# Mixture of experts: eight places for expert weights instead of four, and one register record for each pack of rows

### What does this kernel compute?

```python
# T = 64 * 164 tokens, E = 64 experts, H = 128, F = 512, TOP_K = 2
C = CAP_FACTOR * (T * TOP_K // E)                     # 656 places for each expert
probs = softmax(x2 @ wr)
gate_v, gate_i = top_k(probs, TOP_K)
gate_v = gate_v / sum(gate_v)
ef, gf = gate_i.reshape(-1), gate_v.reshape(-1)
pos = place of each choice among those of its expert
keep = pos < C
buf = zeros((E, C, H)).at[ef, posc].add(tok)
h = gelu(einsum('ech,ehf->ecf', buf, w1) + b1[:, None, :])
y = einsum('ecf,efh->ech', h, w2) + b2[:, None, :]
ys = y[ef, posc] * (gf * keep)[:, None]
return x + ys.reshape(T, TOP_K, H).sum(axis=1)
```

### What does the change do?

The ring of weights has eight places (`WRING`), and so has the ring of `b2`. The room comes from one wide tile that `rt`, `keys`, `w1c`, the ring and the tiles of the patch stage share in turn. The sync engine loads eight experts ahead of the stage, and reports a load when three later ones have been issued rather than one; there are four semaphores for landed loads instead of two. VectorE's three tables (`soon`, `now`, `wait`) are interleaved in records of four numbers, and VectorE loads one record ahead of each pack, in place of three loads of four numbers ahead of four packs. The loaded values of `wait` were checked against bounds on the chip, and are now masked by `& 127`. Packs, products and transfers are the same in number and size.

```diff
 RING = 4
+WRING = 8
...
-        rt = two("rt", [128, 8, N])
+        wide = sb("wide", [128, 9344])
+        rt = [wide[:, i * 8 * N:(i + 1) * 8 * N].rearrange("p (g n) -> p g n", g=8) for i in range(2)]
...
-        keys = two("keys", [128, 4, 2, N])
+        keys = [wide[:, (i + 2) * 8 * N:(i + 3) * 8 * N].rearrange("p (j g n) -> p j g n", j=4, g=2) for i in range(2)]
+        spare = wide[:, 32 * N:32 * N + 32 * H]
...
+        wring = wide[:, 0:2 * WRING * F].rearrange("p (b w) -> p b w", b=WRING)
+        w1c = [wide[:, (2 * WRING + i) * F:(2 * WRING + i + 1) * F] for i in range(2)]
...
+        record = tab[0:1, 2:6, :].rearrange("p t n -> p (t n)").bitcast(U32)
+        soon_f, now_f, wait_f = (record[:, t::4] for t in range(3))
...
         def block_order(eng, ahead, turned, first_part, second_part):
 
             def step(m, p, look):
-                first_part(m + (p + 1) // RING, (p + 1) % RING, look[p])
-                turned(m + (p + 2) // RING, (p + 2) % RING, look[p])
-                second_part(m, p, look[p])
+                here = look[p]() if callable(look[p]) else look[p]
+                first_part(m + (p + 1) // RING, (p + 1) % RING, here)
+                turned(m + (p + 2) // RING, (p + 2) % RING, here)
+                second_part(m, p, here)
...
             def load_weights(m, b):
-                e = bass.ds(m * RING + b, 1)
-                done = weights_in[b % 2]
+                e = bass.ds(m * WRING + b, 1)
+                done = weights_in[b % 4]
...
             def landed(m, b):
-                sp.wait_ge(weights_in[b % 2], m * 96 + 48 * (b // 2 + 1))
+                sp.wait_ge(weights_in[b % 4], m * 96 + 48 * (b // 4 + 1))
                 sp.sem_inc(weights_ready, 1)
 
-            for b in range(RING):
+            for b in range(WRING):
                 load_weights(0, b)
-                if b:
-                    landed(0, b - 1)
+                if b >= 3:
+                    landed(0, b - 3)
             sp.wait_ge(table_step, 13)
-            with sp.Fori(0, E // RING - 1) as m:
-                for b in range(RING):
-                    done = sp.value_load(end_u[0:1, bass.ds(m * RING + b, 1)], min_val=3, max_val=BLOCKS_MAX + 2)
+            with sp.Fori(0, E // WRING - 1) as m:
+                for b in range(WRING):
+                    done = sp.value_load(end_u[0:1, bass.ds(m * WRING + b, 1)], min_val=3, max_val=BLOCKS_MAX + 2)
                     sp.wait_ge(ey_ready, done)
                     settled(sp)
                     load_weights(m + 1, b)
-                    if b:
-                        landed(m + 1, b - 1)
+                    if b >= 3:
+                        landed(m + 1, b - 3)
                     else:
-                        landed(m, RING - 1)
-            landed(E // RING - 1, RING - 1)
+                        landed(m, b + WRING - 3)
+            for b in range(WRING - 3, WRING):
+                landed(E // WRING - 1, b)
...
-            def needed(m):
-                return nc.values_load_multi_w_load_instructions(
-                    wait_u[:, bass.ds(m * RING + RING, RING)], [dve.engine], min_val=1, max_val=E)[1]
-
-            block_order(dve, lambda m: list(zip(entries(dve, soon_u, m * RING + RING, RING - 1),
-                                                entries(dve, now_u, m * RING + RING, RING - 1), needed(m))),
+            def looked_up(m, p):
+                why = "the table is clamped on the chip"
+                soon, now, wait, _ = nc.values_load_multi_w_load_instructions(
+                    record[:, bass.ds((m * RING + RING + p) * 4, 4)], [dve.engine], min_val=0, max_val=E,
+                    skip_runtime_bounds_check_because=why)[1]
+                return (nc.s_assert_within(soon, 0, WRING - 1, skip_runtime_bounds_check_because=why),
+                        nc.s_assert_within(now, 0, WRING - 1, skip_runtime_bounds_check_because=why),
+                        wait & 127)
+
+            block_order(dve, lambda m: [lambda p=p: looked_up(m, p) for p in range(RING)],
                         copy_slots, lambda m, p, look: None, results)
```

More of the change, by code:

```diff
@@ L135, in program @@
         hT = [cut(0, 772 + i * F, F).rearrange("p (f c) -> p f c", f=FC) for i in range(2)]
[L136 to L143, removed]
+        wring = wide[:, 0:2 * WRING * F].rearrange("p (b w) -> p b w", b=WRING)
+        w1c = [wide[:, (2 * WRING + i) * F:(2 * WRING + i + 1) * F] for i in range(2)]
+        count64 = cut(0, 772, BLOCKS_MAX)
+        ended = cut(0, 772 + BLOCKS_MAX, BLOCKS_MAX)
+        chunk = cut(0, 772 + 2 * BLOCKS_MAX, BLOCKS_MAX)[0:1, :]
+        ey = [cut(0, 1796 + i * H, H) for i in range(RING)]
+        b2r = cut(1, 0, WRING * H).rearrange("p (b h) -> p b h", h=H)
+        tab = cut(1, WRING * H, 6 * (BLOCKS_MAX + RING)).rearrange("p (t n) -> p t n", n=BLOCKS_MAX + RING)
+        row_u, expert_u = (tab[0:1, t, :].bitcast(U32) for t in range(2))
+        now_flat = hin[0][0:1, :, :].rearrange("p t c -> p (t c)")[:, 0:BLOCKS_MAX + RING]
+        now_u = now_flat.bitcast(U32)
+        record = tab[0:1, 2:6, :].rearrange("p t n -> p (t n)").bitcast(U32)
+        soon_f, now_f, wait_f = (record[:, t::4] for t in range(3))
         sums = two("sums", [128, BLOCKS, 32])
@@ L168, in program, with early @@
         weight = [t[:, :, :].rearrange("p t e -> p (t e)") for t in before]
[L171 to L189, removed]
+        def early(o, shape):
+            n = shape[1] * (shape[2] if len(shape) > 2 else 1) * (shape[3] if len(shape) > 3 else 1)
+            flat_part = spare[0:shape[0], o:o + n]
+            if len(shape) == 2:
+                return flat_part
+            if len(shape) == 3:
+                return flat_part.rearrange("p (a b) -> p a b", a=shape[1])
+            return flat_part.rearrange("p (a b c) -> p a b c", a=shape[1], b=shape[2])
+        xs = [store[0:ROWS, i * 4608:(i + 1) * 4608].rearrange("p (c y w) -> p c y w", c=3, y=16) for i in range(2)]
+        xr = store[0:ROWS, 2 * 4608:3 * 4608].rearrange("p (j f) -> p j f", j=NP)
+        xT = [wide[:, 8 * N + i * 576:8 * N + (i + 1) * 576].rearrange("p (g c) -> p g c", g=2) for i in range(2)]
+        tokT = early(0, [128, 2, 288])
+        gpad = early(576, [128, GRP, 8, 8])
+        tok = early(1600, [2 * IMG, 8, H])
+        tok2 = early(2624, [2 * IMG, 8, H])
+        tstat = early(3648, [2 * IMG, 8, 6])
+        tmv = early(3696, [2 * IMG, 8, 2])
+        tve = early(3712, [2 * IMG, 8])
+        trs = early(3720, [2 * IMG, 8])
         eu = [sb(f"eu{p}", [128, 1], U32) for p in range(RING)]
@@ L275, in program @@
         scat_out = sems("scat_out")
-        weights_in = sems("weights_in")
+        weights_in = [sem(f"weights_in{p}") for p in range(4)]
         weights_ready = sem("weights_ready")
@@ L371, in step @@
             def step(m, p, look):
-                first_part(m + (p + 1) // RING, (p + 1) % RING, look[p])
-                turned(m + (p + 2) // RING, (p + 2) % RING, look[p])
-                second_part(m, p, look[p])
+                here = look[p]() if callable(look[p]) else look[p]
+                first_part(m + (p + 1) // RING, (p + 1) % RING, here)
+                turned(m + (p + 2) // RING, (p + 2) % RING, here)
+                second_part(m, p, here)
             last = BLOCKS_MAX // RING - 1
-            look = ahead(-1)
+            look = [l() if callable(l) else l for l in ahead(-1)]
             turned(0, 0, look[2])
@@ L384, in block_order @@
                     step(m, p, look)
-            look = ahead(last)
+            look = [l() if callable(l) else l for l in ahead(last)]
             step(last, 0, look)
@@ L766, in second_product @@
                 ins.then_inc(ey_ps, 1)
-            block_order(pe, lambda m: entries(pe, now_u, m * RING + RING, RING - 1), turn_slots, first_product, second_product)
+            block_order(pe, lambda m: entries(pe, now_u, m * RING + RING, WRING - 1), turn_slots, first_product, second_product)
         @block.scalar
@@ L1357, in block_tables @@
                 dve.memset(ringw[:, 0:1], 1.0)
-                dve.memset(tab[0:1, 0:4, :], 0.0)
-                dve.memset(wait_u, 1)
-                dve.tensor_reduce(nblk[:, 3:4], ident[0:E, RING - 1:E:RING], AX.X, ALU.add).then_inc(table_step, 1)
+                dve.memset(tab[0:1, :, :], 0.0)
+                dve.memset(now_flat, 0.0)
+                dve.tensor_reduce(nblk[:, 3:4], ident[0:E, WRING - 1:E:WRING], AX.X, ALU.add).then_inc(table_step, 1)
                 dve.wait_ge(table_step, 1)
-                dve.tensor_scalar(ringw[:, 1:2], nblk[:, 3:4], -float(RING), 1.0, ALU.mult, ALU.add)
+                dve.memset(wait_f, 1)
+                dve.tensor_scalar(ringw[:, 1:2], nblk[:, 3:4], -float(WRING), 1.0, ALU.mult, ALU.add)
                 dve.tensor_reduce(nblk[:, 0:1], own[:, 0:E], AX.X, ALU.add).then_inc(table_step, 1)
@@ L1383, in block_tables @@
```

(5 more changed lines are left out.)

### What does the profiler show before the change?

One profiled execution on the slowest core, in us unless ns is written; L12 is line 12 of the kernel. 1 busy time (PEld: TensorE's weight loads), 2 busy tenths in 40 slices (PEclk: granted clock), 3 DMA queues, 4 the chain that ended last, 5 costly groups with the idle time before them and its releaser, 6 DMA issues.

```text
span 2780.8 us, 65951 instructions
## 1 busy us (share of the span) xinstructions
PE 2240.8 (81%) x19725; PEld 1834.6 (66%) x19726; DVE 1802.3 (65%) x5208; ACT 1056.7 (38%) x2481; POOL 1507.2 (54%) x1834
## 2 busy tenths in 40 slices
PE   4548999998999989999899998999957777778750
PEld 3436777767777677777777777677736777677750
DVE  3346777777777777777777777777744344444448
ACT  0014434444344443444434444344423444444430
POOL 0324656666566666665666656666554555555540
PEclk9769999999999999999999999999979999999985
DMA  7870000000000000000000000000014553411127
GB/s 187 193 153 11 15 20 12 11 12 13 18 11 11 12 13 16 9 9 11 10 14 9 8 10 10 14 8 9 9 46 138 169 149 106 129 38 26 26 52 197
DMA packets 182118, 133.01 MB, mean 48 GB/s; under 512 B 43036, under 2 KB 161385, under 8 KB 182088
## 3 DMA queue, kind: packets, MB, share of 16 engines
q10 hardware_dynamic: 89760, 62.00, 9.5%
q1 hardware_dynamic: 55752, 58.56, 6.9%
q0 software_dynamic: 36576, 12.07, 2.3%
HBM read 78.98 MB, written 68.51 MB: 53 GB/s over the span
## 4 chain that ended last, share of the span: by engine, by line
PE 50%; DVE 18%; issue 10%; ACT 6%; DVEq 6%; SPq 3%; POOL 3%; DMA 2%; ACTq 1%; POOLq 0%
PE ps L559 10%; PE ps L618 6%; PE ps L567 6%; PE ps L756 5%; PE ps L763 4%; PE ps L632 4%; PE ps L625 4%; DVE rt L1274 4%; PE ps L599 3%; DVEq L1414 2%; PE ps L570 2%; DVE mx L1176 2%; PE ps L608 2%; DVE qkb L1282 2%; ACT big L804 2%
## 5 line engine op out<-in xcount | busy, mean ns | idle before, releaser
L804 ACT ACTIVATE big<-ps 82x656 f32<-82x656 f32 x512 | 363.9, 711 | 846.6 <-PE ps L559 846.6
L559 PE MATMUL ps<-qm,keys 128*82 128x164 f32 x4096 | 648.2, 310 | 28.5 <-DVE qm L1329 27.0
L559 PEld LDWEIGHTS ps<-qm,keys 128*82 128x82 f32 x4096 | 574.3, 155 | 84.7 <-issue 50.8
L1176 DVE TENSOR_REDUCE mx<-ps 82x4 f32<-82x656 f32 x512 | 413.3, 835 | 129.1 <-PE ps L599 120.3
L1005 POOL DMA_INDIRECT slots_x<-x,scu x256 | 366.8, 1433 | 157.1 <-issue 156.8
L1056 POOL DMA_INDIRECT choice_y<-big,eu x228 | 239.8, 1052 | 282.4 <-DVE big L1410 135.6
L900 ACT ACTIVATE big<-ps,b1c 128x128 f32<-128x128 f32 x912 | 261.1, 368 | 345.2 <-PE ps L756 344.8
L756 PE MATMUL ps<-big,keys 128*128 128x128 f32 x1824 | 255.0, 284 | 139.7 <-DVE big L1403 136.1
L756 PEld LDWEIGHTS ps<-big,keys 128*128 128x128 f32 x1824 | 225.2, 194 | 157.6 <-issue 154.0
L1025 POOL TENSOR_TENSOR qk<-rt 128x656 f32<-128x656 f32 x64 | 143.8, 2247 | 306.9 <-DVE rt L1274 306.9
L1400 DVE COPY keys<-spare 128x512 f32 x228 | 142.9, 627 | 205.1 <-issue 138.3
(11 more groups left out here) (175 smaller groups left out, 3464.0 us busy)
## 6 DMA issues: line engine op xcount, KB each, us to landing
spare<-in_w SPq DMA_DIRECT2D x128, 256.0 KB
slots_x<-zeros ACTq DMA_DIRECT2D x4, 5289.0 KB, 55.6
big<-slots_x ACTq DMA_DIRECT2D x228, 64.5 KB
choice_y<-zeros ACTq DMA_DIRECT2D x32, 328.0 KB
store<-in_x SPq DMA_DIRECT2D x64, 108.0 KB
big<-choice_y ACTq DMA_DIRECT2D x16, 320.0 KB
spare<-choice_y ACTq DMA_DIRECT2D x16, 320.0 KB
slots_x<-x,scu POOLq DMA_INDIRECT x256, 4.2
```

Source lines behind the costliest of these rows:

```text
L559: ins = pe.matmul(bank(p, j, HALF, g * N, (g + 1) * N), keys[p][:, j, g, s * HALF:(s + 1) * HALF], qm[p][:, g, :], start=True, stop=True)
L804: act.activation(pT[p][:, s, 4 * half:4 * half + 4, :].rearrange("p (b g) n -> p b (g n)", b=2), R[p][0:HALF, 2 * half:2 * half + 2, 0:2 * ...
L1176: dve.tensor_reduce(mx[p][:, s, :].rearrange("p (g j r) -> p j g r", g=2, j=4)[:, b:b + 2, :, HD], R[p][0:HALF, b:b + 2, 0:2 * N].rearrang ...
```

### What were the times without the change?

| | |
|---|---|
| time, median of 3 runs | 2787.45 us (2783.56 to 2789.0) |
| the profiled execution's own time | 2782.54 us |
| its span | 2780.8 us |
| PE busy | 2240.8 us (81%) |
| VectorE (DVE) busy | 1802.3 us (65%) |
| ScalarE (ACT) busy | 1056.7 us (38%) |
| GpSimd (POOL) busy | 1507.2 us (54%) |

### What did the forecast say?

It took VectorE's gap at each turn of four packs, and late weights where experts are short, to bound the expert stage, with GpSimd next; 34 us plus 12 us made 46 us, so 2741 us, 8 in 10 between 2718 and 2767.

### What happened to the run time?

The kernel now needs 3.1% less time.

The kernel takes 2702.26 us (median, 2699.64 to 2705.22) against 2788.22 us before: ratio 0.9693, 95% interval 0.9676 to 0.9711, so 86 us less. The prediction had the direction, but 2741 us and a range down to 2718 us only.

A forecast was written before the change was run, and what follows sets the result against it.

The forecast's parts named there:

- VectorE's gap ahead of four packs: Expert stage: VectorE stands still 2.78 us before each turn of four packs, then TensorE waits 2.25 us for its copy.
- one load in each pack: Expert stage: one unchecked load per pack replaces the gap, estimated 0.55 us, a good part hidden where VectorE waits for TensorE.
- GpSimd's scatter of the results: Expert stage: the next bound, 1.43 us busy plus 0.90 us fixed wait, about 2.33 us a pack.
- the size of GpSimd's round: Expert stage: about 2.33 us, near 2.43 us with friction; packs from 2.58 us, 0.15 us on 228 packs, 34 us.
- some friction: Expert stage: allowance that raised GpSimd's time per pack from about 2.33 us to near 2.43 us.
- the weights: Between 2100 and 2500 us: eight places let weights run further ahead; of some 19 us lost, 12 come back.
- The way to slower: Expert stage: 0.55 us loads exposed in every pack, row loads held up some 10 us, about 2794 us; slower: 0.05.

### Why the gain was larger than predicted

**The main cause: four checks of bounds in VectorE's instruction queue.** Every engine works through the packs of 128 rows in a loop, four packs to a turn. At the head of every turn VectorE loaded twelve numbers into registers, and checked the four of `wait` against bounds; the change masks them instead. The chain of waits of the kernel before shows the head of a turn (start, us, what; DVEq is VectorE's queue):

```profile
2549.06 0.34 DVEq L393
...
2549.53 0.34 DVEq L393
...
2550.00 0.34 DVEq L1414
2550.34 0.03 issue
2550.37 0.19 DVEq L1414
...
2550.66 0.19 DVEq L1414
...
2550.94 0.18 DVEq L1414
...
2551.21 0.18 DVEq L1414
```

The three steps of 0.34 us are loads of four numbers each; the four steps of 0.18 to 0.19 us behind the last load belong to the checks, one about every 0.28 us, 1.1 us in all. VectorE did nothing else in that time and TensorE waited for its next weight copy (2.25 us at the head of a turn), so a turn was longer by that much. With these checks alone taken out of the kernel before, and nothing else changed, VectorE's gap at the head of a turn fell from 2.78 to 1.73 us, TensorE's wait to 1.06 us, a late turn from 10.13 to 9.10 us, and the kernel took 2726.66 us: 60 us of the 86. 57 turns of 1.05 us are 60 us.

**The other parts.** Taking the records of one pack as well, with four places, gave 2720.18 us, 6 us more; the intervals of these two runs overlap, so this share isn't settled. With eight places it is 2702.26 us, 18 us more. Taken the other way round, eight places alone, with the old reading of registers, took 2773.26 us, 13 us less than before; leaving out the checks there gave 2718.19 us, 55 us more; spreading the loads over the packs then gave the last 16 us. So spreading the loads was not the main part. Loads at the head of a turn, without checks, reached 2.26 us a pack late in the stage in the old layout, and GpSimd's operations and waits filled the time there too (94.2 + 82.0 + 23.1 + 3.1 = 202.4 us between 2400 and 2600 us; what crosses an edge counts whole), so little was left to gain. In the layout of the change they reached only 2.43 us: there a quarter of GpSimd's transfers, 21 of 83, began during a weight copy of VectorE and took 1.45 us on average, the others 1.12 us; why the two meet more often in that layout stays open. The 18 us are those of the sync engine's whole edit: places, semaphores and the later reports were not tried apart.

A small part is TensorE's clock. Between 2100 us and the last weight copy it was granted 1.2 GHz in place of 2.4 GHz for 3.4 us three times in the trace before, and never in the trace after; with eight places alone, seven times. The turn around 2562.60 us took 11.66 us in place of 10.13 us; at 1.5 us each, an estimate from that one turn, the three are 4.6 us. The stretch (the column ahead of the last two is the granted clock, 0.50), and the products at its start, eight in 2.07 us in place of 1.15 us after a wait of 2.28 us:

```profile
2562.60:2566.00 3.40, 3.21 (x15) 3.21 (x16) 1.19 (x6) 1.45 (x4) 1.29 (x2) 0.50 0.01 0
```

```profile
2562.79 2.07 PE L756 MATMUL ps<-big,keys 128*128 128x128 f32 x8 [2.28 <-DVE big L1403]
```

**What was right.** The prediction took VectorE's gap ahead of four packs for what bound the stage where weights didn't, and one load in each pack for mostly hidden. Both held: after the change VectorE's weight copy waits on its own register work for 6.7 us in the whole stage, and on TensorE for 129.4 us. GpSimd's scatter of the results was named as the next bound, and it is: with one small operation more on GpSimd in each pack the kernel after took 2738.83 us, 37 us more, and the kernel before 2787.08 us, no more than without.

**The step that failed: the size of GpSimd's round.** The prediction said that a pack can't get shorter than GpSimd's round for it, the small operation on the row numbers and the indirect transfer with the waits ahead of them. It put this at 1.43 us busy and 0.90 us of wait, 2.33 us, and then raised it to 2.43 us "with some friction"; so a pack was to go from 2.58 to 2.43 us, 34 us in all. After the change the pack takes 2.27 us and the round 2.28 us. The 0.15 us on 228 packs are 34 us of the 39 us by which the forecast of 2741 us missed. The friction, for which no row was named, is 0.10 us of it, 23 us; without it the same sum gives 2718 us. The other 0.05 us is a busy time of 1.32 us in place of 1.43 us, and a wait of 0.96 us in place of 0.90 us. The groups of GpSimd show the error, before (2500 to 2600 us) and after (2400 to 2600 us; count | busy, mean ns | idle before, releasers):

```profile
L1056 POOL DMA_INDIRECT choice_y<-big,eu x39 | 41.0, 1051 | 43.4 <-DVE number L1405 21.9 <-DVE big L1410 12.5 <-POOL eu L1052 9.0
L1052 POOL TENSOR_SCALAR eu<-number 128x1 uint32<-128x1 f32 x39 | 14.8, 379 | 1.4
```

In the kernel after the same two groups stand at 95.5 us, 1085 ns, with 81.5 us idle, and 20.5 us, 233 ns, with 3.2 us idle, for 88 packs: 95.5 + 81.5 + 20.5 + 3.2 = 200.7 us fill the 200 us (what crosses an edge counts whole), so GpSimd does nothing but its round, 1.09 + 0.93 + 0.23 + 0.04 us. The mean of 379 ns before was not the price of the small operation: from 2500 to 2600 us it took 231 to 238 ns by itself, and 444 to 587 ns where it began during VectorE's weight copy, and then ended 0.08 us after the copy. After the change VectorE waits for GpSimd ahead of the number copy, and the operation falls in that pause. A busy time taken from a schedule that another engine set was carried over as if it were fixed.

The 2.58 us a pack before is not quite the pace either: 100 us at that place held the one turn of 11.66 us at the lower clock. An undisturbed turn took 10.13 us before and 9.11 us after, 2.53 and 2.28 us a pack, and this difference on 57 turns is 58 us. The stage got shorter by 83 us in the traces; less these 58 us and the clock's 4.6 us, some 20 us are left, which by this subtraction are the waits on weights.

**The smaller error: the weights.** The prediction put what waits on late weights cost at some 19 us, and expected 12 of them back. The eight places brought 18 us on top of VectorE's change, 6 us more than expected; with four places the wait on weights stayed at 65.0 us in the trace, with eight it was 2.1 us. That the places are worth more behind the first gain (18 us) than alone (13 us) fits a faster pace that asks for weights sooner, but this was not tried by itself; the four further stretches at the lower clock in the trace with eight places alone, 6 us by the estimate above, would explain the difference as well.

**The way to slower** named in the prediction, a load of 0.55 us exposed in each pack, did not come about: the load fits where VectorE waits for TensorE.

### What carries over to other kernels?

Look into an idle time whose releaser is "issue" instruction by instruction, in the chain of waits: register work, here checks of values that the chip had already clamped, can cost as much as the loads, and taking it out is a smaller edit than moving it. For the engine that binds next, take the shortest duration of its operations and its fixed waits as the floor, and the mean as the other end of the range; here they gave 2.16 us (1.03 + 0.23 + 0.90) and 2.33 us, and the round measured 2.28 us. To know which engine sets a pace, give one a little more work in each round: what was free before the change and costs in full after it tells the bound at once.

### What did the runs show of the hardware?

A load of four numbers into VectorE's registers took 0.34 us in all runs (the median; the longest 0.62 us). The Trainium skill ("DMA: Bandwidth & Descriptors", Latency and other measured facts) gives a floor of about 600 ns for `tensor_load`; these rows are shorter, and they decide.

GpSimd's operation on 128x1 took 0.23 us by itself, and where it began during VectorE's copy of 128x512 in SBUF it ended only when the copy was over: in the trace before all 91 that began so ended 0.08 to 0.10 us after the copy. Indirect transfers that began during the copy ended 0.93 us or more after it in the run with eight places and loads without checks at the head of the turn. In the kernel before (merged timeline):

```profile
2547.03 0.64 DVE L1400 COPY keys<-spare 128x512 f32 x1
...
2547.17 0.58 POOL L1052 TENSOR_SCALAR eu<-number 128x1 uint32<-128x1 f32 x1
...
2549.75 0.24 POOL L1052 TENSOR_SCALAR eu<-number 128x1 uint32<-128x1 f32 x1
```

The Trainium skill ("GPSIMD Engine Reference", Key points) says that GpSimd shares its SBUF interfaces with VectorE, and contends with VectorE's instructions in a 2-port mode or with two SBUF inputs. The trace agrees that the two get in each other's way; whether this copy, with one input and 1.2 ns an element (627 ns for 512), runs in such a mode no run here shows.
